# Decoder layer in fp32: column sums of the K and Q weights from GpSimd chunk additions and one product of ones each, with the first two tiles in another order

**Profile.** One profiled execution on the slowest core, in us unless ns is written; L12 is line 12 of the kernel. 1 busy time (PEld: TensorE's weight loads), 2 busy tenths in 40 slices (PEclk: granted clock), 3 DMA queues, 4 the chain that ended last, 5 costly groups with the idle time before them and its releaser, 6 DMA issues. The chain is left out here.

```text
span 526.6 us, 9384 instructions
## 1 busy us (share of the span) xinstructions
PE 519.1 (99%) x2516; PEld 419.0 (80%) x2531; DVE 455.6 (87%) x1098; ACT 289.4 (55%) x680; POOL 412.2 (78%) x519
## 2 busy tenths in 40 slices
PE   8999999999999999999999999999999999999996
PEld 7788888888878888888887788888888888888752
DVE  5998988898788868898987689999999999999985
ACT  6343332433555323424333356877777777778884
POOL 3688978877667769888786745699999999998775
PEclk9999999999999999999999999999999999999999
DMA  7236211218112112212110011133333333333323
GB/s 279 86 94 229 80 62 59 80 41 278 46 40 82 40 45 76 72 50 81 40 41 20 4 43 57 41 82 102 100 102 100 102 101 103 101 101 98 102 73 120
DMA packets 41487, 45.44 MB, mean 86 GB/s; under 512 B 21305, under 2 KB 21689, under 8 KB 41435
## 3 DMA queue, kind: packets, MB, share of 16 engines
q1 hardware_dynamic: 41435, 44.85, 27.5%
HBM read 32.90 MB, written 8.39 MB: 78 GB/s over the span
## 5 line engine op out<-in xcount | busy, mean ns | idle before, releaser
L1531 PE MATMUL bank<-wqh,R 128*128 128x512 f32 x384 | 131.8, 404 | 0.1
L1531 PE MATMUL bank<-wkh,R 128*128 128x512 f32 x384 | 130.5, 401 | 0.3 <-DVE wkl L972 0.3
L1531 PE MATMUL bank<-R 128*128 128x512 f32 (+1 forms) x480 | 121.2, 394 | 0.3 <-DVE R L972 0.2
L1531 PEld LDWEIGHTS bank<-R 128*128 128x128 f32 (+1 forms) x480 | 90.0, 188 | 22.2 <-DVE R L972 1.6
L1531 PEld LDWEIGHTS bank<-wqh,R 128*128 128x128 f32 x384 | 72.3, 188 | 18.4 <-DVE wql L972 0.5
L1531 PEld LDWEIGHTS bank<-wkh,R 128*128 128x128 f32 x384 | 72.5, 189 | 17.9 <-issue 0.5
L554 ACT ACTIVATE R<-yo 128x512 fp32r<-128x512 f32 x32 | 20.2, 632 | 114.2 <-PE bank L1531 112.9
L378 POOL TENSOR_TENSOR R<-yo,R 128x512 fp32r<-128x512 f32 x32 | 41.5, 1298 | 51.9 <-ACT R L554 51.9
L1531 PE MATMUL bank<-wkl,R 128*128 128x512 f32 x192 | 76.2, 397 | 0.0
L1531 PE MATMUL bank<-wql,R 128*128 128x512 f32 x192 | 75.9, 395 | 0.0
L368 POOL TENSOR_TENSOR F<-F 128x256 f32<-128x256 f32 x64 | 58.0, 906 | 10.1 <-DVE F L1010 6.7
(11 more groups left out here) (134 smaller groups left out, 1033.0 us busy)
## 6 DMA issues: line engine op xcount, KB each, us to landing
xin<-in_x SPq DMA_DIRECT2D x64, 256.0 KB, 2.7
yo<-in_x_T SPq DMA_DIRECT2D x32, 256.0 KB, 2.8
out<-yo SPq DMA_DIRECT2D x29, 256.0 KB, 2.3
wo_s<-wo_s SPq DMA_TRANSPOSE x108, 2.3
q_x<-in_wk SPq DMA_DIRECT2D x4, 256.0 KB, 3.9
q_x<-in_wq SPq DMA_DIRECT2D x4, 256.0 KB, 6.0
q_x<-in_rhs_T SPq DMA_DIRECT2D x1, 1024.0 KB, 5.4
q_x<-in_wa_T SPq DMA_DIRECT2D x1, 1024.0 KB, 7.6
```

Source lines behind the costliest of these rows:

```text
L1531: last = pe.matmul(ps, a(c), m(c), start=opens and c == 0 and k == 0, stop=closes and c == n - 1 and k == 2)
```

**Starting point.**

- median of 3 runs: 528.49 us (527.97 to 529.94)
- the profiled execution: 528.68 us, span 526.6 us
- TensorE busy (PE): 519.1 us, 99%
- VectorE busy (DVE): 455.6 us, 87%
- GpSimd busy (POOL): 412.2 us, 78%
- ScalarE busy (ACT): 289.4 us, 55%
- granted TensorE clock: 0.999

**Reference program.**

```python
x = x + attn(_layernorm(x), Wq, Wk, Wv, Wo)      # x: (2, 2048, 512) fp32
x = x + xattn(ctx_1024, _layernorm(x), W_a, W_p, V_p)
x = x + ffn(_layernorm(x), rhs)

def attn(x, Wq, Wk, Wv, Wo):                      # 16 heads of 32
    q, k, v = x @ Wq, x @ Wk, x @ Wv              # split by heads
    q, k = relu(rope(q)), relu(rope(k))
    vk  = einsum('bhke,bhkd->bhed', pad(v, 1.0), k)
    num = einsum('bhed,bhld->bhle', vk, q)
    return (num[..., :-1] / (num[..., -1:] + EPS)) @ Wo
```

**Patch.** GpSimd adds up the four row chunks of the weight as loaded, in three additions, into `wsum`; TensorE makes one fp32 product of ones with that sum, and ScalarE copies the bank over `wsum` as before. The product for Q now comes after the second tile's K product. ScalarE's `first_norm(1)` moves ahead of the copy for Q; VectorE's `q_centre(0)` moves behind the statistics of tile 2 and `k_centre(1)`.

```diff
@@ GpSimd
+            def chunk_sum(name, n, src):
+                pool.wait_ge(w_in[f"{name}0"], 16)
+                pool.wait_ge(w_in[f"{name}1"], 16)
+                pool.tensor_tensor(wsum[:, n, :], src[:, 0, :], src[:, 1, :], ALU.add).then_inc(s[f"{name}_half"], 1)
+                pool.wait_ge(s[f"{name}_half"], 1)
+                pool.wait_ge(w_in[f"{name}2"], 16)
+                pool.tensor_tensor(wsum[:, n, :], wsum[:, n, :], src[:, 2, :], ALU.add).then_inc(s[f"{name}_half"], 1)
+                pool.wait_ge(s[f"{name}_half"], 2)
+                pool.wait_ge(w_in[f"{name}3"], 16)
+                pool.tensor_tensor(wsum[:, n, :], wsum[:, n, :], src[:, 3, :], ALU.add).then_inc(s[f"{name}_pre"], 1)
+
             xT_lo(0)
+            chunk_sum("wk", 0, wk_s)
             xT_lo(1)
             norm_scale(1, 0, 0, "qmul", 0)
+            chunk_sum("wq", 1, wq_s)
             norm_scale(1, 1, 0, "qmul", 0)
             xT_lo(2)
             k_rope(0)
@@ ScalarE
             first_norm(0)
             x_hi(0)
             xT_hi(2)
+            first_norm(1)
             column_sum("wq", 1, psY[0])
-            first_norm(1)
             k_hi(0)
@@ VectorE
             k_centre(0)
             x_statistics(1)
             k_mul(0)
-            q_centre(0)
             norm_bias(1, 1, 0)
             x_statistics(2)
+            k_centre(1)
+            q_centre(0)
             q_mul(0)
-            k_centre(1)
             k_lo(0)
@@ TensorE
-            def column_sums(name, hi, lo, ps):
+            def column_sum(name, n, ps):
                 pe.wait_ge(s["ones_set"], 1)
-                for c in range(DC):
-                    pe.matmul(ps[:, :], ones_r[:, :], hi[:, c, :], start=c == 0, stop=False)
-                    last = pe.matmul(ps[:, :], ones_r[:, :], lo[:, c, :], start=False, stop=c == DC - 1)
-                last.then_inc(s[f"{name}_sum"], 1)
+                pe.wait_ge(s["const_set"], 4)
+                pe.wait_ge(s[f"{name}_pre"], 1)
+                pe.matmul(ps[:, :], ones[:, :], wsum[:, n, :], start=True, stop=True).then_inc(s[f"{name}_sum"], 1)
@@
             first_products()
             k_product(0)
-            column_sums("wk", wkh, wkl, psX)
+            column_sum("wk", 0, psX)
             q_product(0)
-            column_sums("wq", wqh, wql, psY[0])
             k_product(1)
+            column_sum("wq", 1, psY[0])
             k_product(2)
             q_product(1)
             pe.wait_ge(s["wsum_set"], 2)
```

More of the change, by code:

```diff
@@ L165, in decoder_kernel @@
             bn1_done stats1 eps1 rstd1 norm1_set normed1
-            ones_set wk_sum wq_sum wsum_set kc_set qc_set
+            ones_set wk_half wk_pre wq_half wq_pre wk_sum wq_sum wsum_set kc_set qc_set
             xTh_set xTl_set K_done Q_done Y_done
```

**Forecast.** The prediction took TensorE to bound the kernel: 2.0 us of its time saved, 2.5 us added before TensorE is saturated again, so +0.5 us; it gave 528.8 us, range 526.6 to 530.4 us.

**Outcome.** Run time went up by 1.2%.

The changed kernel takes 534.88 us (median of 6 runs, 534.42 to 537.08) against 528.61 us of the kernel before in the same series (527.97 to 529.94): ratio 1.0125, 95% interval 1.0106 to 1.0144, so 6.3 us slower. The span of the profiled execution is 533.1 us.

The account below looks back on a forecast made before the run.

Parts of the forecast that it names:

- TensorE is the bound, and what is taken from it counts only without new waits: TensorE has no idle time from 16.45 to 26.00 us; work removed counts only if no new wait appears before it.
- Two sums at 1.0 us less each: On TensorE, each set of eight products of ones (1.87 us) becomes one fp32 product; 2.0 us goes in all.
- Six additions of 1.3 us each, the first three done at 9.6 us: On GpSimd, 1.3 us per addition; the K sum just ready in time, GpSimd's second split and norm scale 0.5 us later.
- The last three wq splits move by 0.5 us as a block: VectorE's splits (11.64 to 13.53 us) move 0.5 us; the first Q product ends near 14.85 instead of 14.58 us.
- The new order, with the Q sum behind the second tile's K product, would cost nothing: On TensorE, K product 1 runs at once; with the second sum in its place K product 2 starts near 18.6, not 19.26 us.
- The first Y sum waits for GpSimd's split of x: GpSimd's split of x would end near 25.5 us, so TensorE's first Y sum starts 0.5 us later than its 25.00 us.
- The case named for the other side: GpSimd's chain catches up in idle time before the first Q rope, VectorE's splits not held up: 526.8 us.

**Why the prediction was wrong.**

The prediction was 528.8 us, 0.3 us slower than before, with a range of 526.6 to 530.4 us; the kernel took 534.88 us, 6.3 us slower and outside it. The forecast's own sum was +0.5 us, which makes 529.0 us from the 528.49 us it started from; the 528.8 us given is 0.2 us less, which changes nothing in what follows.

**The main cause.** GpSimd's additions of the weight chunks and VectorE's splits of the weights (which make the low halves) hold each other up, and TensorE waits for the splits. Seven of the eight splits took 0.69 us in the kernel before; in the changed one the medians of the two groups were 1.53 and 1.70 us; the last three splits of the Q weight (wq) together went from 1.89 to 5.01 us. Putting the six additions alone into the kernel before, with a result that nobody reads and in the old order, cost 5.5 us (533.81 against 528.36 us). Keeping the additions and all orders, but giving the splits one operand in PSUM, brought the kernel to 530.10 us, with splits of 0.68 to 0.69 us. So the cause is the two engines' access to SBUF. It isn't that the additions' results come late, and their time in GpSimd's own list costs little at most: without any additions the same orders took 529.57 us, 0.5 us less, with intervals that overlap. The Trainium skill (SBUF — State Buffer, "Summary: rules for kernel authors") states that of such a pair the second to issue is fully blocked until the first finishes. Here one addition and one split together took 1.69 us, where 1.29 and 0.69 us would make 1.98 one after the other, so they overlapped by 0.3 us, and the measurement decides.

**TensorE is the bound, and what is taken from it counts only without new waits: right.** It was shown with no idle time from 16.45 to 26.00 us before, and with 1.45 us of it in the same stretch after.

**Two sums at 1.0 us less each: right in size, partly passed on.** The fp32 product for the Q sum held TensorE for 0.87 us (0.86 forecast) in place of 1.87 us; the one for the K sum took 1.14 us, as it began at a granted clock of half. With one fp32 product (of the first row chunk alone) in place of each eight, no additions and the old order, the kernel took 527.29 instead of 528.49 us: 1.2 us of the 2.0 us came through.

**Six additions of 1.3 us each, the first three done at 9.6 us: this step failed.** The price was read from an operation of GpSimd that did not run beside a VectorE operation with two operands in SBUF, and the other side of the price was left out: what an addition costs VectorE. The splits were kept at 0.69 us and took 1.53 and 1.70 us. The three additions for the K weight (wk) ended at 10.8 us, GpSimd's split and scale after them 2.3 us late instead of 0.5 us (0.6 us of it from a weight chunk that landed later in this profile), and the first Q product ended at 19.8 us instead of the 14.85 us forecast. That one term holds 5.0 of the 5.6 us by which the first Y sum came later than forecast (31.11 against 25.5 us). The trace of the kernel before had the warning: three of its four wk splits took 0.69 us, but the first, which ran beside GpSimd's first split of x, took 1.20 us:

```profile
4.05 1.27 POOL L378 TENSOR_TENSOR R<-yo,R 128x512 fp32r<-128x512 f32 x1 [3.01 <-ACT R L554]
4.66 1.20 DVE L972 TENSOR_TENSOR wkl<-q_x,wkh 128x512 fp32r<-128x512 f32 x1 [2.73 <-ACT wkh L554]
```

**The last three wq splits move by 0.5 us as a block: wrong.** They started 2.3 us late (13.94 instead of 11.64 us) and also lasted 3.1 us longer (5.01 instead of 1.89 us).

**The new order, with the Q sum behind the second tile's K product, would cost nothing: wrong.** It was counted only in the start of the third tile's K product. Behind the Q sum hangs Q centre 0 (the centring of the first tile's Q) on VectorE, then the multiply, GpSimd's rope and its split of x, for which the first Y sum waits. With the order alone changed, Q centre 0 started at 19.86 instead of 17.38 us and the kernel took 530.42 us, 2.1 us more. With the order and the short products, but no additions, it still took 529.57 us, 1.2 us more than before: the order costs more than the products gain.

**The first Y sum waits for GpSimd's split of x: right, but 31.11 us and not 25.5 us.** In the changed kernel TensorE waited 1.37 us for it, and after it TensorE had no room in which to catch up, so nearly the whole delay went to the end. In the kernel before this wait was hidden: the split ended at 24.85 us and the Y sum started at 25.00 us, just as the Q product ahead of it was done (in the changed kernel 30.97 and 31.11 us). TensorE and the chain over the other engines were level there, so any delay of the chain beyond that showed at once.

**The case named for the other side** (VectorE's splits not held up, most of 2.0 us kept, 526.8 us) needed the old order and additions that cost nothing; even with the additions left out, the new order took 529.57 us, and with the old order and no additions the short products gave 527.29 us.

In sum, from the medians: additions 5.45 us and order 2.06 us when put in one at a time, products -1.20 us; together 6.31 us, measured 6.3 us. Each of the three is known to 0.5 to 1 us, so agreement this close is partly luck.

**What to carry to other kernels.**

Before work is moved to GpSimd, list what VectorE does in the same microseconds: where both read two tensors in SBUF, each addition of 1.3 us here turned a split of 0.69 us into one of 1.6 us, and that is a cost even if nobody waits for the addition. Look in the trace for one instruction of the group with an odd duration; that is where the price can be read beforehand. If the work has to be there, one operand of VectorE in PSUM kept the two apart here (530.10 instead of 534.88 us, though with low halves that were no true differences). And a small product that opens a chain over three engines (sum, centre, multiply, rope, split) shouldn't be put behind a large one to keep TensorE busy.

**What the runs showed of the hardware.**

- VectorE's 128x512 split with both operands in SBUF alternates with GpSimd's 128x512 addition in the changed kernel: one pair each 1.69 us, both slowed (0.69 to 1.7 us, 1.29 to 1.61 us). Even a one-column addition of GpSimd, 0.19 us alone (15.09 us in the kernel before), took 0.64 us beside a split and ended 0.06 us after it:

```profile
12.14 0.95 DVE L986 TENSOR_TENSOR wql<-q_x,wqh 128x512 fp32r<-128x512 f32 x1
...
12.51 0.64 POOL L362 TENSOR_TENSOR st<-st,consts 128x1 f32<-128x1 f32 x1
```

- With the splits' second operand in PSUM, VectorE's operations with one operand in PSUM (splits 0.68 to 0.69 us, centre 0.75 us) or a single SBUF operand (statistics, 0.69 us) kept their time beside the additions, which took 1.27 to 1.30 us.
- An fp32 product of 512 columns, shown as two instructions, takes 0.86 to 0.87 us until the next product starts, beside 0.23 us for one of fp32r.
- In the changed kernel the granted clock fell to half (1.2 GHz; 0.55 as the mean of 9.77 to 13.60 us) after TensorE had waited 0.84 and 0.72 us for wk splits, and it was full again in the stretch from 16.45 us on. With the additions alone put into the kernel before, TensorE waited 0.65, 0.71 and 0.73 us for them and the clock in that stretch was 1.00; the loss was 5.5 us all the same.
